# Fused patch embedding, state-space mixer and routed MLP: the software-pipelined loops of all five engines written out turn by turn

## What was changed

The loop is gone from all five engines: every turn is written out, with constants in all waits, addresses and table places. Since `m` is None everywhere, the extra waits on `s_tick` and the register arithmetic go too. Order of steps, buffers and transfers are the same.

```diff
         def exists(name, q):
             return q.within(0, NG - 1) if name in BLOCK_OPS else q.within(0, NP - 1)
 
-        def iterations(eng, steps, body):
+        def iterations(steps, body):
             offs = [(off, NG - 1 if name in BLOCK_OPS else NP - 1) for name, _, _, off in steps]
-            first = min(-off for off, _ in offs)
-            end = max(top - off for off, top in offs)
-            lo = max((5 if top == NP - 1 else 2) - off for off, top in offs)
-            hi = min(top - off for off, top in offs)
-            if name_is_sp(steps):
-                hi -= 2
-            n = (hi - lo + 1) // 2
-            for i in range(first, lo):
+            for i in range(min(-off for off, _ in offs), max(top - off for off, top in offs) + 1):
                 body(Index(None, i))
-            with eng.Fori(0, n) as m:
-                for k in range(2):
-                    body(Index(m, lo + k))
-            for i in range(lo + 2 * n, end + 1):
-                body(Index(None, i))
-
-        def name_is_sp(steps):
-            return steps is SP_STEPS
...
-            iterations(sp, SP_STEPS, iteration)
+            iterations(SP_STEPS, iteration)
...
-            iterations(pool, POOL_STEPS, iteration)
+            iterations(POOL_STEPS, iteration)
...
-            iterations(act, ACT_STEPS, iteration)
+            iterations(ACT_STEPS, iteration)
...
-            iterations(dve, DVE_STEPS, iteration)
+            iterations(DVE_STEPS, iteration)
...
-            iterations(pe, PE_STEPS, iteration)
+            iterations(PE_STEPS, iteration)
```

## The computation

```python
h = concatenate([einsum('bcij,ce->bije', pooled, channel_weights), txt], axis=1)   # 64 x 324 x 192
# mixer
x_in  = (xn * ln_g + ln_b) @ W_in + b_in                                           # 384 wide
x_act = silu(causal_conv4(x_in) + b_conv)
xs, ds = split(x_act @ W_xp + b_xp)
dt = softplus(x_act @ W_dt + b_dt)
v  = scan(exp(-dt) * carry + ds * exp(-dt / 2))                                    # along the tokens
us = exp(-k * dt) * v + bterm * expm1(-k * dt) / expm1(-dt)
h  = h + concatenate([xs + us @ W_us + b_us, x_act[..., 192:]]) @ W_out + b_out
# MLP: 8 routed experts (192 wide), top 2, beside a shared one (768 wide)
routed = sum over the two experts of gate_e * (silu(x @ w_gate_e) * (x @ w_up_e)) @ w_down_e
shared = silu(x @ ws_gate) * (x @ ws_up) @ ws_down
h = h + alpha * shared + (1 - alpha) * routed
```

## The kernel as it stood

| | us |
|---|---|
| median of 3 runs | 2816.77 (2815.98 to 2823.61) |
| the profiled execution's own time | 2808.6 |
| its span | 2806.9 |
| TensorE busy | 2430.5 (87%) |
| VectorE busy | 2036.2 (73%) |
| ScalarE busy | 1293.8 (46%) |
| GpSimd busy | 1398.7 (50%) |

### Its profile

One profiled execution on the slowest core, in us unless ns is written; L12 is line 12 of the kernel. 1 busy time (PEld: TensorE's weight loads), 2 busy tenths in 40 slices (PEclk: granted clock), 3 DMA queues, 4 the chain that ended last, 5 costly groups with the idle time before them and its releaser, 6 DMA issues.

```text
span 2806.9 us, 56016 instructions
## 1 busy us (share of the span) xinstructions
PE 2430.5 (87%) x15479; PEld 2308.9 (82%) x15479; DVE 2036.2 (73%) x7041; ACT 1293.8 (46%) x3176; POOL 1398.7 (50%) x1471
## 2 busy tenths in 40 slices
PE   3159999999898999999898989999998999997563
PEld 2049889999898989999898989898898999997563
DVE  3269888888787878788787878887787888762221
ACT  0145555555454545555454545555454555542221
POOL 1013335555455555545454555555454555564455
PEclk9569999999999999999999999999999999999877
DMA  5443355555554556655565545556565655445751
GB/s 138 139 155 105 104 159 156 159 163 161 150 153 131 155 138 160 165 148 153 141 164 149 155 130 151 144 160 162 139 162 140 165 162 157 94 100 144 192 111 31
DMA packets 347428, 403.17 MB, mean 144 GB/s; under 512 B 58730, under 2 KB 311227, under 8 KB 346975
## 3 DMA queue, kind: packets, MB, share of 16 engines
q1 hardware_dynamic: 254308, 331.36, 37.7%
q0 software_dynamic: 86688, 65.95, 14.7%
q10 hardware_dynamic: 6106, 1.96, 0.3%
HBM read 310.35 MB, written 94.54 MB: 144 GB/s over the span
## 4 chain that ended last, share of the span: by engine, by line
PE 36%; DVE 18%; issue 15%; POOL 14%; DMA 11%; SPq 4%; ACT 2%; DVEq 0%; POOLq 0%; ACTq 0%
PE gu L1454 12%; PE acc L1454 11%; PE misc L1454 10%; POOL out_dram L751 5%; POOL expert_rows L736 4%; DMA out_dram<-y,rows 4%; DVE pooled L1079 4%; DMA rows<-expert_rows 3%; SPq L460 2%; POOL out_dram L787 2%; POOL h L722 2%; DMA expert_weights<-wb 1%; PE misc L1482 1%; PE misc L1560 1%; DVE stats L1089 1%
## 5 line engine op out<-in xcount | busy, mean ns | idle before, releaser
L751 POOL DMA_INDIRECT out_dram<-y,rows x360 | 584.0, 1622 | 202.7 <-issue 109.5
L736 POOL DMA_INDIRECT expert_rows<-xnf,pos x384 | 396.7, 1033 | 401.6 <-DVE xnf L1223 282.8
L1454 PE MATMUL acc<-dnw,hid 128*108 128x192 f32 x2304 | 440.0, 327 | 0.0
L1079 DVE TENSOR_REDUCE pooled<-ring 128x28 f32<-128x448 f32 x672 | 391.9, 611 | 44.5 <-DMA ring<-in_x_dram 41.0
L713 POOL TENSOR_TENSOR rstd<-rstd,power 108x3 f32<-108x3 f32 x128 | 126.5, 989 | 559.8 <-DVE negm L1097 559.7
L1454 PEld LDWEIGHTS acc<-dnw,hid 128*108 128x108 f32 x2304 | 373.4, 174 | 2.5
L1454 PE MATMUL acc<-wb,bhid 128*108 128x192 f32 x1680 | 318.1, 347 | 49.2 <-issue 34.6
L1454 PEld LDWEIGHTS acc<-wb,bhid 128*108 128x108 f32 x1680 | 293.4, 186 | 59.3 <-issue 54.7
L1108 DVE SCALAR_TENSOR_TENSOR conv<-xin,taps,conv 128x324 f32<-128x324 f32 x576 | 316.9, 554 | 16.6 <-ACT conv L891 2.8
L1454 PE MATMUL gu<-mlpA_hi,upA_hi 128*128 128x324 f32 x768 | 301.0, 392 | 0.4 <-DVE bhid L1306 0.4
L942 ACT ACTIVATE hid<-gu 128x324 f32<-128x324 f32 x384 | 167.0, 436 | 275.0 <-PE gu L1454 274.2
(11 more groups left out here) (277 smaller groups left out, 5557.0 us busy)
## 6 DMA issues: line engine op xcount, KB each, us to landing
ring<-in_x_dram SPq DMA_DIRECT2D x1344, 112.0 KB
wb<-expert_weights SPq DMA_DIRECT2D x105, 960.0 KB, 7.6
rows<-expert_rows SPq DMA_DIRECT2D x93, 330.8 KB
out_dram<-res SPq DMA_DIRECT2D x64, 243.0 KB
expert_weights<-wb SPq DMA_DIRECT2D x8, 768.0 KB, 8.9
expert_rows<-xnf,pos POOLq DMA_INDIRECT x384
out_dram<-y,rows POOLq DMA_INDIRECT x372
h<-in_txt_dram SPq DMA_DIRECT2D x64, 81.0 KB
```

The source lines that it names most:

```text
L736: pool.indirect_dma_start(xs[:, :], bass.IndirectOffsetOnAxis(ap=pos[0:TM, q.z, b, 3 * r + m:3 * r + m + 1], axis=0), xnf[0:TM, q.z, b, m, ...
L751: pool.indirect_dma_start(out_rows, bass.IndirectOffsetOnAxis(ap=rows[n][0:TM, t, ROW - 1:ROW].bitcast(U32), axis=0), y[0:TM, p, t, :], No ...
L1079: dve.tensor_reduce(pooled[:, tile, 2 * G * j:2 * G * (j + 1)], ring[:, c % RING, :].rearrange("p (t k) -> p t k", k=PATCH), AX_X, ALU.add ...
L1454: return nc.tensor.matmul(dst, w, m, start=start, stop=stop)
```

## Expected

TensorE, busy 87% of the span, was taken to set the pace together with VectorE's chain of steps. Between 48 us for jumps and 78 us by turns, it took a 58 us gain, predicting 2759 us, within 2734 to 2792.

## On the chip

The kernel now needs 4.2% less time.

The changed kernel took 2698.05 us (2695.41 to 2703.19), the kernel before 2816.38 us beside it: a ratio of 0.9579, 95% interval 0.9555 to 0.9604, or 4.2% faster: 118 us by the medians, 119 by the ratio.

What follows compares the result with a forecast made beforehand.

Steps and rivals of the forecast that it cites:

- 11 x 4.35 = 48 us: At VectorE's jumps back: 11 trips, each losing 4.35 us to issue, 48 us in all if the engines' stalls overlap.
- The second measure: Looped turns took 76.9 us each, two turns without a jump back 73.3; 22 turns at 3.6 us less give 78 us.
- The 78 us: Saving over 22 looped turns at 3.6 us less each, taken as the upper figure for the gain.
- fuller store traffic: In later turns: probably explains some of the 78 us in place of the loops; no separate size given.
- waits for rows: Waits for rows from DRAM may absorb a part of the gain; no separate size given.
- Register arithmetic: Work before waits and addresses that goes with the loops; the prediction gave it no saving of its own.
- Instruction fetch: Code brought by the two instruction queues, 2.49 + 1.42 MB before, should not grow much, as loop bodies seem fetched each trip.
- The feared stall of 2 us per turn: Engines run out of straight code in each of 24 turns while TensorE hid the jumps' 48 us: 2865 us; slower 0.03.

## Looking back

### Why the prediction was right in direction and half the size

- **The main cause, shown.** The time was lost where an engine's loop jumps back. VectorE's sequencer gave nothing for 3.7 to 5.1 us at each of 10 jumps, TensorE's for 3.4 to 4.1 us at each of 11. With VectorE's loop alone put back into the changed kernel it took 2745.8 us, with TensorE's alone 2739.7, against 2698.1: by the ratios 51 and 43 us of the 119. With the loops of the other three engines alone it took 2721.4 us, 29 us by the ratios. Each of the three figures is uncertain by about 16 us.
- **The step that failed: "11 x 4.35 = 48 us is what I take for the jumps alone, if the stalls of the engines overlap".** They do not. TensorE's own jump comes 27 us after VectorE's (1336.0 and 1362.9 us in one trip) and stops it again for 3.0 to 3.6 us, 43 us in all when its loop is alone. The row that showed it, 31.7 us of issue before the weight loads of the down product, had been read as part of the same stall. That 48 us comes near what VectorE's jumps cost alone (51) is partly luck: 11 trips have 10 jumps back, and with VectorE's loop alone its stalls of 49.5 us reached TensorE as 28.0 + 4.5 us of waiting, to which 20 us at half the clock add about 10.
- **A term left out: the clock.** The prediction put it at nothing. After TensorE had stood still the granted clock fell to half for 3.4 us (twice for 6.8), 16 times between 560 and 2300 us, and once after the change. By the busy time of one matmul, 153.4 against 150.7 ns, that is about 29 of the 98 us that 10431 matmuls took longer in the stretch of 1700 us. These are part of what the single loops cost, not beside it.
- **The second measure, 22 turns at 3.6 us less, was too small by its reference.** It compared looped turns (76.9 us) with two turns of 73.3 us from before the first jump; the changed kernel's turns take 72.3 us on average and often 71.2. Turns without a jump are rare in the kernel before: VectorE jumps in one turn of each trip and TensorE in the other (77.2 and 77.1 us on average). Beside the second of those two turns (73.2 us), only the last turn of VectorE's loop is free of both:

```profile
L1260 DVE SCALAR_TENSOR_TENSOR c<-c x1: 141/141/141, 2191.4 to 2191.4; 16x1 f32<-16x1 f32 x1
...
L1260 DVE SCALAR_TENSOR_TENSOR c<-c x1: 322/322/322, 2262.7 to 2262.7; 16x1 f32<-16x1 f32 x1
```

It took 71.3 us, with both engines still on registers (SyncE had left its loop by then), and 22 turns at 5.6 us less would have been 123 us. So one or two turns are a weak reference here: single turns of the changed kernel scatter from 71.2 to 75.1 us, and 1 us in the reference is 22 us in the forecast. The 78 us was besides discounted for fuller store traffic and for waits for rows; no such cost showed, as the changed kernel's turns took 72.3 us on average with that traffic.
- **The single costs sum to 122 us, and 119 were gained, but they are not simply side by side in the kernel before.** There TensorE waited only 11.3 us for rows, against 31.1 with SyncE's loop alone. In their place VectorE stood a second time, 1.0 to 2.0 us about 10 us behind each of its jumps (12.9 us in all), and TensorE's second stop behind VectorE's jump cost 16.7 us, where it cost 4.5 with VectorE's loop alone. With four turns per trip the second stall came again, 6.9 us in 4 times; in no kernel with the loop of VectorE alone, or without it, did it come. So the loops act on each other, and that the sum fits so well is partly chance. SyncE jumps about 4 us after VectorE and both load code then; that this is the reason was not tested.
- **Register arithmetic: right to give it nothing on VectorE and TensorE, wrong on SyncE.** With VectorE's loop alone, turns with no jump took 71.5 us on average, and with TensorE's alone 72.6, on registers all the way; the changed kernel's take 72.3. SyncE's loop alone cost 20 us by the medians: TensorE waited 31.1 us for rows and not 15.3, and four loads took SyncE 3.16 us and not 2.55. Its jumps were over 2.8 to 3.7 us before a buffer was free for its next load, turns with and without one took 73.5 and 73.4 us, and with four turns per trip, and 4 jumps instead of 9, the wait for rows was still 28.1 us. This points to the register forms of the issues and not to SyncE's jumps, but it is not shown: a SyncE with registers and no jump was not run, as a loop of a single trip comes out with constants.
- **Instruction fetch did not become a limit: right.** Straight code drew 3.19 MB, less than the loops' 3.91 MB, and showed no new stall. The feared stall of 2 us per turn did not come. That the loop bodies are fetched again on each trip was right for VectorE, TensorE and SyncE, whose loops alone added 32, 26 and 34 packets to the instruction queues, and this is most likely what the stall at a jump is; no run changed the fetch and nothing else.
- **Left open.** ScalarE's and GpSimd's share (29 us for three engines, 21 for SyncE alone by the ratios) cannot be told from zero. What each engine's loop costs in the kernel before, next to the others, was not measured: loops were only put back one by one, never taken out one by one.

The page "Runtime: NRT & Kernel Launch" of the Trainium skill, section "Instruction fetch mechanics", says that a taken branch whose target is out of the current two-page window forces a fetch of the target before execution goes on, and that this favours full unrolling. The traces agree: the jumps of VectorE, TensorE and SyncE took 3.4 to 5.3 us with a packet of code inside, while ScalarE's and GpSimd's took 0.24 to 0.31 us, until ScalarE's loop grew from 350 to 689 records per trip and its jumps to 2.4 to 3.2 us.

### What to carry to other kernels

Where several engines run one software pipeline, count the loop's jump back once for each engine, at the place in the turn where that engine makes it: stalls at different places add, and the clock of TensorE can fall behind each. Read the cost against several turns in which no engine of the path jumps (with one loop alone every second turn is one), rather than against one or two turns at the start. To cut it without writing all turns out, put more turns into a trip (four in place of two gained 46 of 119 us), but see whether a larger body makes an engine pay that did not before, as ScalarE did, and look at the engine that issues loads for the cost of registers.

### What the runs showed of the hardware

- The stall at a jump back is not the same on all engines: from the jump to the next record of the engine's sequencer 3.7 to 5.1 us on VectorE (605 records per trip), 3.4 to 4.1 on TensorE (2042), 3.7 to 5.3 on SyncE (454), but 0.24 to 0.28 us on ScalarE (350) and 0.28 to 0.31 on GpSimd (134).
- The size of the loop's body bears on it: ScalarE's jump took 0.24 to 0.28 us with 350 records per trip and 2.4 to 3.2 us with 689. GpSimd's stayed at 0.28 to 0.31 us with 134 and with 262. An activation that was already queued starts 0.31 to 0.32 us after ScalarE's jump and hides the stall from whoever reads only the engine's own instructions.
- Loops on VectorE, TensorE and SyncE moved more code than straight turns (32, 26 and 34 packets more), loops on ScalarE and GpSimd less (31 packets fewer).
- A stop of about 3 us was followed by 3.4 us at TensorE's lower clock (1.2 GHz) in most trips of the kernel before; in the kernel with TensorE's loop alone, behind 8 of its 11 jumps.
- On SyncE, two loads of the images stood mostly 0.64 to 0.75 us apart with constant addresses and 0.81 to 0.92 us apart with addresses from registers.
